# Two token sets share one pass over the weights: B's last chunks move behind W1's, five weight chunks are cast DRAM to DRAM later on, and set 1's tokens are issued on two queues

## The diff under test

In the first pass the chunks are taken in the order B0, W1 0 and 1, B1, W1 2 to 5, B2, W1 6 and 7, B3 (before: each B followed by two of W1), by PE and by ACT's evictions. Five chunks (19 to 23) are cast DRAM to DRAM in place of three, behind casts 9, 10, 12, 13 and 15 in place of casts 3 and 6. Set 1's tokens are issued without a wait for the first cast, two blocks on SyncE's queue behind set 0's, two on ACT's queue after set 0's last normalization. DVE makes the tables of state blocks 4 to 7 after `state` 3 in place of `state` 1, and four gate additions stand between `ln_stats(K0)` and `ln_finish(K0)`. PE's wait for the last two B evictions stands at the bank that needs each.

```diff
+FIRST_UP = ([("B", 0), ("W1", 0), ("W1", 1), ("B", 1)] + [("W1", _i) for _i in range(2, 6)]
+            + [("B", 2), ("W1", 6), ("W1", 7), ("B", 3)])
+FIRST = (FIRST_UP + [("W2", _i) for _i in range(4)] + [("C", 0), ("C", 1)]
...
-PRE_FROM = NCH - 3
+PRE_FROM = NCH - 5
+PRE_IN = [sum(SLOT[m] == SLOT[n] for m in range(PRE_FROM, n + 1)) for n in range(NCH)]
...
+    def second_rows(tb):
+        return bass.AP(x_d.ap().tensor, (N + tb * 128) * H, [[H, 128], [1, H]])
...  SyncE
-        eng.wait_ge(*landed(0))
-        for tb in range(TB):
-            eng.dma_start(xt[1][:, tb * H:(tb + 1) * H],
...
+        for tb in range(2):
+            eng.dma_start(xt[1][:, tb * H:(tb + 1) * H], second_rows(tb)).then_inc(d_x1[tb], 16)
...
-        for n in (15, 16, 17):
-            keep_sums(n)
-            keep_blocks(n + 3)
+        keep_sums(15)
+        keep_blocks(18)
+        keep_sums(16)
+        keep_sums(17)
...  GpSimd
             if n == N_COPY + 3:
-                eng.wait_ge(t_w1, 64)
+                eng.wait_ge(t_bu, 16)
...
+        PRE_AFTER = [9, 10, 12, 13, 15]
         for n in range(NCH):
             cast(n)
-            if n == 3:
-                pre_cast(PRE_FROM)
-                pre_cast(PRE_FROM + 1)
-            if n == 6:
-                pre_cast(PRE_FROM + 2)
+            if n in PRE_AFTER:
+                pre_cast(PRE_FROM + PRE_AFTER.index(n))
...  TensorE
-            eng.wait_ge(a_vv, 16)
             eng.wait_ge(a_h1, 64)
...
+                        if q == 0 and g == 0 and b < 4:
+                            eng.wait_ge(a_vv, 15 + b // 2)
...  ScalarE
         first_norm(0, 3)
+        for tb in range(2, TB):
+            eng.dma_start(xt[1][:, tb * H:(tb + 1) * H], second_rows(tb)).then_inc(d_x1[tb], 16)
...  VectorE
                 state(m, p, xsr_of[s], xsi_of[s])
-                if p == 1:
+                if p == 3:
                     tables_high(4, (6, 7, 8))
...
             ln_stats(K0)
+            for j in range(8, 12):
+                gate_pair(j)
+            sums(20)
             ln_finish(K0)
-            sums(20)
-            for j in range(8, 16):
+            for j in range(12, 16):
                 gate_pair(j)
```

More of the change, by code:

```diff
@@ L31 @@
     ORDER += [("B", _i), ("W1", 2 * _i), ("W1", 2 * _i + 1)]
-FIRST = (ORDER + [("W2", _i) for _i in range(4)] + [("C", 0), ("C", 1)]
+FIRST_UP = ([("B", 0), ("W1", 0), ("W1", 1), ("B", 1)] + [("W1", _i) for _i in range(2, 6)]
+            + [("B", 2), ("W1", 6), ("W1", 7), ("B", 3)])
+FIRST = (FIRST_UP + [("W2", _i) for _i in range(4)] + [("C", 0), ("C", 1)]
          + [("W2", _i) for _i in range(4, 8)] + [("C", 2), ("C", 3)])
@@ L255, in landed @@
         if n < NCH:
-            return d_cast[SLOT[n]], 16 * CASTS[n] + 16 * (n >= PRE_FROM)
+            return d_cast[SLOT[n]], 16 * CASTS[n] + 16 * PRE_IN[n]
         return d_w[SLOT[n]], 16 * LOADS[n]
@@ L362, in sync_program @@
                 eng.dma_start(par[:, :], par_d.ap()).then_inc(d_par, 16)
-        eng.wait_ge(*landed(0))
-        for tb in range(TB):
-            eng.dma_start(xt[1][:, tb * H:(tb + 1) * H],
-                          bass.AP(x_d.ap().tensor, (N + tb * 128) * H, [[H, 128], [1, H]])
-                          ).then_inc(d_x1[tb], 16)
+        for tb in range(2):
+            eng.dma_start(xt[1][:, tb * H:(tb + 1) * H], second_rows(tb)).then_inc(d_x1[tb], 16)
         eng.wait_ge(*landed(3))
@@ L594, in first_pass @@
             bu_pair(1, 1)
-            for ch in (2, 3):
+            for kind, i in FIRST_UP[4:]:
                 for s in range(2):
[L597 to L603, removed]
+                    if kind == "B":
+                        bu_pair(i, s)
+                    else:
                         for ml in range(4):
-                            w1_pair(s, ch, ml)
-            eng.wait_ge(a_vv, 16)
+                            w1_pair(s, i, ml)
             eng.wait_ge(a_h1, 64)
@@ L985, in first_pass @@
             evict_pair_vv(7)
-            for p in range(16, 32):
+            for p in range(16, 48):
                 evict_pair_h1(p)
[L988 to L992, removed]
+            for p in range(8, 12):
+                evict_pair_vv(p)
+            for p in range(48, 64):
+                evict_pair_h1(p)
+            for p in range(12, 16):
+                evict_pair_vv(p)
             for j in range(8):
```

## The program it belongs to

```
xn  = layernorm(x)                                   # x: (8, 8192, 1024)
Bu  = einsum('ph,blh->blp', (B_re + 1j*B_im) * gamma[:, None], xn)
xs  = scan over l of  s = Lambda * s + Bu            # complex, P = 1024 states
s   = real(einsum('hp,blp->blh', C_re + 1j*C_im, xs)) + D * xn
h   = relu(xn @ W1 + b1)                             # 1024 -> 4096
g   = silu(h @ W2 + b2)                              # 4096 -> 1024
out = x + s * g
```

## Baseline

| what | value |
|---|---|
| measured time, median of 3 | 2617.98 us (2615.4 to 2619.53) |
| the profiled execution: its own time, span of its slowest core | 2626.99 us, 2625.9 us |
| PE busy in the span | 2572.1 us (98%) |
| DVE busy in the span | 2140.1 us (81%) |
| spans of the cores | 2610.6 to 2625.9 us |
| granted clock over the span | core 4 0.984, core 0 0.993 |
| granted clock of core 4, 140 to 220 us / 240 to 360 us | 0.81 / 1.00 |
| DMA share on core 4, 40 to 120 us / 160 to 240 us | 1.01 to 1.09 / 0.40 to 0.56 |
| core 4, DVE: statistics of set 1's first tokens start | 51.93 us |
| core 4, DVE: `state` 0 and `state` 1 start | 61.60 and 71.97 us |
| core 4, DVE: `state` 2 starts, after `tables_high(4, ...)` | 95.35 us |
| core 4, DVE: the last `state` starts its last operation | 240.39 us |
| core 4, PE: W2's first matmul, C's first matmul | 237.54 and 292.96 us |
| core 4, PE: 128 matmuls 128x512 of W1 (from 154.48 us) | 33.61 us |

### One profiled run, no edit

One profiled execution on the slowest core, in us unless ns is written; L12 is line 12 of the kernel. 1 busy time (PEld: TensorE's weight loads), 2 busy tenths in 40 slices (PEclk: granted clock), 3 DMA queues, 4 the chain that ended last, 5 costly groups with the idle time before them and its releaser, 6 DMA issues.

```text
span 2625.9 us, 37846 instructions; the slowest of 8 cores (2610.6 to 2625.9 us)
## 1 busy us (share of the span) xinstructions
PE 2572.1 (98%) x12128; PEld 1173.6 (45%) x12128; DVE 2140.1 (81%) x2945; ACT 958.7 (37%) x1345; POOL 26.4 (1%) x49
## 2 busy tenths in 40 slices
PE   5899999999999999999999999999999999999998
PEld 3344444444444444444444444444444444444443
DVE  6996648969789696978969799696978969698797
ACT  5222123243333434334343333434333343433432
POOL 0000000000000000000000000000000000000000
PEclk9789999999999999999999999999999999999999
DMA  9965987685876758677585866758677585876756
GB/s 194 175 160 145 186 229 259 236 275 207 288 241 231 267 208 302 212 262 270 205 282 200 290 241 238 263 208 300 210 270 269 202 283 194 300 240 233 268 175 226
DMA packets 114929, 619.84 MB, mean 236 GB/s; under 512 B 10032, under 2 KB 16176, under 8 KB 51376
## 3 DMA queue, kind: packets, MB, share of 16 engines
q1 hardware_dynamic: 101760, 579.66, 64.9%
q0 software_dynamic: 6448, 31.46, 6.8%
q10 hardware_dynamic: 6528, 6.29, 0.9%
HBM read 576.75 MB, written 68.94 MB: 246 GB/s over the span
## 4 chain that ended last, share of the span: by engine, by line
PE 83%; DVE 9%; issue 3%; DMA 3%; ACT 1%; DVEq 0%; ACTq 0%; SPq 0%; POOLq 0%
PE PS L555 29%; PE PS L688 24%; PE PS L546 14%; PE PS L755 12%; PE PS L621 3%; DMA xt<-x 2%; PE PS L642 1%; DVE yy L1280 1%; DVE pq L1271 1%; DVE pq L1272 1%; PE PS L520 1%; DVE pq L1291 1%; DVE pq L1274 1%; DVE xsr L1297 1%; DMA ring<-w 0%
## 5 line engine op out<-in xcount | busy, mean ns | idle before, releaser
L555 PE MATMUL PS<-xT,ring 128*128 128x512 bf16 x3776 | 831.1, 381 | 0.5 <-DVE h L1336 0.5
L688 PE MATMUL PS<-ring,h 128*128 128x512 bf16 x2688 | 585.0, 379 | 4.9 <-ACT PS L1022 3.3
L555 PEld LDWEIGHTS PS<-xT,ring 128*128 128x128 bf16 x3776 | 370.8, 98 | 450.8 <-issue 20.8
L910 ACT ACTIVATE h<-PS,par_s 128x512 bf16<-128x512 f32 x448 | 307.9, 687 | 439.0 <-PE PS L555 439.0
L546 PE MATMUL PS<-xT,ring 128*128 128x512 bf16 x1872 | 416.7, 381 | 1.3 <-ACT xT L894 1.3
L688 PEld LDWEIGHTS PS<-ring,h 128*128 128x128 bf16 x2688 | 262.8, 98 | 322.8 <-issue 6.3
L1280 DVE TENSOR_TENSOR_SCAN yy<-ab,carry,pq 128x512 f32<-128x512 f32 x256 | 314.0, 1267 | 0.0
L546 PEld LDWEIGHTS PS<-xT,ring 128*128 128x128 bf16 x1872 | 183.8, 98 | 224.4 <-issue 11.3
L901 ACT ACTIVATE vx<-PS,ab 128x1024 bf16<-128x1024 f32 x112 | 124.8, 1114 | 315.0 <-PE PS L546 311.9
L1022 ACT ACTIVATE PS<-PS 128x512 f32<-128x512 f32 x168 | 97.6, 581 | 228.1 <-PE PS L688 174.0
L1271 DVE TENSOR_TENSOR pq<-vx,cS 128x1024 f32<-128x1024 bf16 x128 | 156.8, 1225 | 22.9 <-DVE xsi L1298 19.1
(11 more groups left out here) (177 smaller groups left out, 2219.9 us busy)
## 6 DMA issues: line engine op xcount, KB each, us to landing
ring<-wt SPq DMA_DIRECT2D x294, 1024.0 KB, 6.1
ring<-wb SPq DMA_DIRECT2D x168, 1024.0 KB, 6.2
xt<-x SPq DMA_DIRECT2D x14, 2048.0 KB, 11.7
out<-xt SPq DMA_DIRECT2D x26, 1024.0 KB, 8.6
ring<-w POOLq DMA_DIRECT2D x18, 1024.0 KB, 12.1
wt<-ring SPq DMA_DIRECT2D x12, 1024.0 KB, 9.8
wb<-ring SPq DMA_DIRECT2D x9, 1024.0 KB, 16.1
wt<-ring SPq DMA_DIRECT2D x9, 768.0 KB, 7.8
```

The source lines that it names most:

```text
L555: inst = eng.matmul(bk(4 + p % 4), w[:, o:o + 128], right[:, kc * N:(kc + 1) * N], start=(kc == 0), stop=(kc == CH - 1))
L688: inst = eng.matmul(bk(bank), left(8 * half + jl, q), columns(w, jl), start=(start and half == 0 and jl == 0), stop=(half == 1 and jl == 7 ...
L910: eng.activation(h1[:, mi * N:(mi + 1) * N], bk(4 + mi % 4), AF.Relu, bias=b1[:, mi:mi + 1]).then_inc(a_h1, 1)
```

## A guess before measuring

PE was taken as the limit, its first-pass idle time carrying to the end: 12 us gained at C's start, 3.5 to 7 us behind it, up to 2 us lost at the start, about 16 us in all: 2602 us, between 2592 and 2613.

## Measured

The kernel needs nearly the same time, 0.2% less.

The changed kernel takes 2613.98 us (median of 22 runs), the kernel before 2618.34 us in the same runs: a ratio of 0.998 (95% interval 0.9973 to 0.9988). The change gains 4.4 us where 16 were forecast, and the time lies just above the range given (2592 to 2613 us). Both medians are over all 22 runs, of which 9 and 5 were slow (the cores of a die at a lower granted clock); the others, from which the ratio comes, have medians of 2612.6 us (2609.6 to 2616.1) and 2618.0 us, and differences between kernels are taken from such runs further on. In the profiled execution the cores take 2598.1 to 2610.5 us; core 1 is the slowest.

The account below looks back on a forecast made before the run.

Parts of the forecast that it names:

- Tokens and the W1 eviction: First pass: PE's waits for set 1's tokens (6.9, 5.2 us) and a W1 eviction (7.5, 12.8 us) should go.
- The start: Start of the first pass: up to 2 us lost to the tokens that share the DMA with the first cast.
- The states on DVE: DVE's 16 `state` calls of 10.4 us, begun at 61.6 us before, can begin some 6 us sooner.
- The wait at C's first chunk: Chunk 16's cast follows chunk 12's late sums: C at 281 us (PE 278.5) on core 4, 262 (near 250) at full clock.
- 12 were in the sum: C's start in the first pass: 12 us gained, from 293 us before on core 4, about 274 at full clock.
- the store of the sums: Before C's first chunk: storing chunk 12's sums takes about 11 us to the next cast's issue.
- 3.5 to 7 us behind it: Behind C's start: a further gain of 3.5 to 7 us.
- the 16 us: Whole kernel: total gain of about 16 us, carried through to the end.
- the 2602 us of the sum: Whole kernel: the time expected after the gain of about 16 us.
- The rival named as strongest: Tokens delay first casts by 5 us, chunks 16 and 17 each hold PE 10 us: 2622 us; no own chance given.

## Afterwards

### Why the prediction was right in its direction and wrong in its size

**The main cause.** The whole change gains 4.4 us (5.4 us between the runs that give the ratio 0.998), because one small part of it takes back about 12 us. This part puts four gate additions and one chunk's sums between `ln_stats` and `ln_finish` on DVE. With the old order put back, and all else of the change kept, the kernel takes 2600.2 us (four runs, 2597.0 to 2602.1), where the changed kernel takes 2612.6 (2609.6 to 2616.1). The late `ln_finish` makes ACT normalize the next tokens (set 2) later: on core 1 it waits 5.00 us in place of 0.92. So ACT issues the eight pieces of x that are read again about when SyncE issues the loop's first weight loads, and from the first piece to the first skip it takes 12.4 us in place of 7.9. From C's second half to the transposes of the next tokens it takes 31.2 us in the mean of the cores in place of 22.9, and PE waits 7 to 12 us there. With the weight loads held until the pieces have landed, and the late order left in, the kernel takes 2603.0 us, so most of the delay's cost comes from the meeting of the two streams. The late order put into the kernel before, and nothing else, makes that stretch 32.5 us in place of 25.1 and the kernel about 8 us slower (2625.3 against 2617.6 us with every core's granted clock at 0.990 or more).

**Tokens and the W1 eviction: right.** The prediction said that PE's waits for set 1's tokens (5 to 7 us) and for a W1 eviction (7.5 and 12.8 us) go. They fell to 0.9 to 2.9 us and to 2.2 us at most, and W2 starts 19.4 us earlier (198.2 us in the mean of the cores, 217.6 us in the mean of the full-clock cores before). The start was to cost up to 2 us. It cost 0.9 us at most on six cores; on cores 4 and 6 PE's first matmul came at 24.4 and 24.5 us, 4 to 5 us later than in the kernel before (19.1 and 20.2 us). One core came at 22.9 us in a kernel with the old order of the tokens, so part of this may be scatter.

**The states on DVE: nearly right.** They were to begin about 6 us sooner. On five cores they began at 56.5 to 56.6 us in place of 60 to 63.4, 3 to 7 us sooner, on core 1 only 2.1 us (59.0 against 61.1), and on cores 4 and 6 no sooner.

**The wait at C's first chunk: mechanism right, the store in it too short.** It was forecast that chunk 12's sums would be late on DVE, and that C would start at 262 us on a full-clock core, where PE could come near 250, and at 281 us on a slow one. C started at 259.9 to 269.0 us, 264.9 in the mean, and PE waited 8.5 to 15.2 us, 11.3 in the mean. So C gained 7.9 us where 12 were in the sum (272.8 us before, not 274). The term that was mis-sized is the store of the sums. It was taken as 11 us to the next cast's issue, which fits core 4 of the kernel before if it is counted from DVE's start on the sums (10.7 us). In the changed kernel this took 13.2 to 19.9 us, 16.0 in the mean. From the store's issue it is 15.5 us on core 1, where the kernel before needs 7.6. The DMA was the reason: its share there is 1.05 in place of 0.55. With three DRAM casts in place of five the share was 0.48, the store took 7.7 us and the wait fell to 3.9 to 7.3 us; with the sums made 20 us earlier and five casts it stayed at 7.2 to 16.5 us. That the casts' extra traffic would be absorbed by the half-empty DMA of that stretch was assumed and never priced. The Trainium skill, in "DMA: Bandwidth & Descriptors", section "Issuing engines are not separate DMA queues", says that DMAs started by the scalar, sync or gpsimd engine end up on the same 16 DMA engines and interleave; the trace agrees, as a store of SyncE takes 7.7 or 15.5 us by what GpSimd has issued.

**What this wait costs by itself stays open.** With three DRAM casts and the sums made 20 us earlier, both in one kernel, PE does not wait for the cast of C's first chunk, and the time is 2611.2 us. But C's start 11.7 us sooner has shrunk to 1.3 us by C's second half, since PE then waits for later chunks, so no run shows the wait at C removed and nothing put in its place. What it costs once DVE's tail is in its old order was not tried either.

**What failed: the end of the first pass.** The prediction passed a gain at C on to the end, plus "3.5 to 7 us behind it", as if nothing behind C's second half had changed. The second term was right: from C's start to its second half 7.4 us are gained, and at the start of that half 15.3 of the 16 us were there (350.0 against 365.3 us in the mean). The diff, though, moves work ahead of `ln_finish`, and this term was missing from the sum: 4 to 6 us by DVE's own rows, and 8.3 us in the stretch once the DMA streams meet. At the transposes 9.2 us are left, and the cores' spans are shorter by 8.0 us in the mean (2604.7 against 2612.7 us, the six full-clock cores before). The kernel with the old order there measured 2600.2 us, near the 2602 us of the sum, and its C started at 262.2 us in the mean. The rival named as strongest was that the tokens delay the first casts by 5 us and that chunks 16 and 17 hold PE for 10 us each. It came out for the start on two cores and for chunk 16 only.

**The range.** 2592 to 2613 us missed by one microsecond, and that it was so near says little, as the gain was about a third of the forecast. The time is that of the slowest core, and the waits differ from core to core. In the profiled execution this is core 1, whose wait at the transposes was the longest of all (12.3 us, in all 0.1 us ahead of the kernel before at the loop's first matmul), while core 5 ended 12.4 us sooner.

### What to carry to other kernels

When a diff mixes a big move with small reorderings, follow each reordered instruction to the queue that waits for it: work slipped in between two halves of a short cross-engine chain (statistics, root, finish, normalize) delays all that stands behind it in the other engine's order, DMA issues included. Before a wait is priced, look at what transfers start at the same moment as the delayed ones; here the pieces and the weight loads, issued on two queues, slowed one another, and 4 to 6 us of delay cost 8. And price traffic that is moved into a "free" stretch by what must be stored there in time, not by the mean share of the DMA.

### What the runs showed of the hardware that was not expected

A DMA-issuing instruction can hold its engine. On core 1 of the changed kernel the last four x pieces took 8.56 us to issue and ACT ran nothing in that time ([8.58 <-issue]); with the loads of the other queue held back the same four took 2.58 us.

DRAM-to-DRAM casts filled the DMA while moving little. With such casts issued at 116.84 and 130.69 us, core 1 of the changed kernel shows from 120 to 160 us:

```profile
120.00:140.00 20.00, 20.00 (x95) 9.08 (x93) 19.02 (x24) 7.56 (x11) 1.85 (x3) 1.00 0.98 154
140.00:160.00 20.00, 20.00 (x94) 9.02 (x93) 18.80 (x24) 7.20 (x8) 2.39 (x4) 1.00 1.03 125
```

that is a share of 0.98 and 1.03 at 154 and 125 GB/s, where a stretch of the kernel before (200 to 220 us) moves 112 GB/s at 0.52. From 190 to 250 us the cast of chunk 15, issued just ahead of the last DRAM cast, took 37.9 us to land; casts in that stretch of the kernel before took 8.2 us.

Behind a long wait PE's first matmuls ran at the lower clock. On core 1 of the changed kernel PE stood still for 11.28 us up to 388.22 us, at the transposes. The granted clock was 0.50 (1.2 GHz) from 380 to 392 us and 1.00 (2.4 GHz) again from 394 us:

```profile
388.00:390.00 2.00, 0.71 (x6) 0.51 (x7) 1.62 (x4) 0.77 (x2) 0.52 (x1) 0.50 0.00 0
394.00:396.00 2.00, 2.00 (x17) 1.06 (x15) 1.71 (x3) 1.79 (x3) 0.67 (x1) 1.00 0.00 0
```

From 385 to 400 us it is 0.72 in the mean, where the kernel before has 0.89:

```profile
385.00:400.00 15.00, 9.39 (x57) 4.99 (x58) 12.44 (x19) 6.62 (x11) 2.72 (x4) 0.72 0.26 79
```

The first four matmuls of C behind the 15.13 us wait took 1.87 us, later groups of four 1.03 us, and C's first half took 30.1 us (268.98 to 299.08 us) against 27.6 us for the same matmuls on core 4 of the kernel before, which did not wait there.
